# First score tile of self-attention: two key halves in one 256-column matmul, their sum finished by VectorE

## The edit

The high and low keys now lie in one buffer, one behind the other, so that one matmul can read the first 128 keys of both. In tile 0 the high queries meet both halves in one matmul of 256 columns: columns 0 to 127 of the bank hold the product with the high keys, columns 128 to 255 that with the low keys. The low queries times the high keys are then accumulated on columns 0 to 127. Tile 0 so has two matmuls where it had three. VectorE adds the second half and the mask into the buffer of probabilities, waits for that addition, and the custom instruction reads it in place of the mask. Tiles 1 to 3 are as they were.

```diff
-    kT = halves_of("kT", 88, 2, [P, S])
+    kT_both = plan.at("kT", 88, [P, 2, S], F32R)
+    kT = [kT_both[:, i, :] for i in range(2)]
...
+    masked = sem("first_masked")
...
         def scores():
-            for t in range(NT):
+            nc.tensor.matmul(s_bank[0][:, 0:2 * P].rearrange("p (k n) -> p k n", k=2), qT[0][:, 0:P], kT_both[:, :, 0:P],
+                             start=True, stop=False)
+            nc.tensor.matmul(s_bank[0][:, 0:P], qT[1][:, 0:P], kT[0][:, 0:P], start=False, stop=True).then_inc(scores_full, 1)
+            for t in range(1, NT):
                 for n, (qp, kp) in enumerate(SPLIT):
...
             for t in range(NT):
                 wait_apart(dve, k, scores_full, i * NT + (t + 1))
                 n = (t + 1) * P
+                rest = k.mask[:, S - n:S]
+                if t == 0:
+                    rest = probs[:, s_at[0]:s_at[0] + P]
+                    nc.vector.tensor_tensor(rest, s_bank[0][:, P:2 * P], k.mask[:, S - P:S], ALU.add).then_inc(masked, 1)
+                    wait_apart(dve, k, masked, i + 1)
                 nc.vector.tensor_tensor_reduce(
                     out=probs[:, s_at[t]:s_at[t] + n], in0=s_bank[t][:, 0:n],
-                    in1=k.mask[:, S - n:S], scale=-SCALE, scalar=3.0e38, op0=ALU.add, op1=ALU.min,
+                    in1=rest, scale=-SCALE, scalar=3.0e38, op0=ALU.add, op1=ALU.min,
                     accum_out=low[:, par, t:t + 1]).then_inc(logits_ready, 1)
```

## The computation

```python
def _L0_attn_ref(x, W_K, W_Q, W_V, W_O):
    k = jnp.einsum('ihd,bpd->biph', W_K, x)
    q = jnp.einsum('ihd,bpd->biph', W_Q, x)
    v = jnp.einsum('ihd,bpd->biph', W_V, x)
    scores = jnp.einsum('biph,biqh->biqp', k, q)
    mask = jnp.tril(jnp.ones((pos, pos), dtype=x.dtype))
    masked = scores * mask - jnp.float32(10000000000.0) * (1.0 - mask)
    attn = jax.nn.softmax(masked / jnp.sqrt(jnp.float32(d_head)), axis=-1)
    z = jnp.einsum('biqp,biph->biqh', attn, v)
    z_flat = jnp.transpose(z, (0, 2, 1, 3)).reshape(b, pos, -1)
    return jnp.einsum('df,bqf->bqd', W_O, z_flat)
```

## The kernel as it stood

| | before |
|---|---|
| median of 3 runs | 1461.12 us (1459.65 to 1461.98) |
| profiled execution | 1461.33 us, its span 1459.5 us |
| PE busy | 1416.3 us (97%) |
| DVE busy | 1086.8 us (74%) |
| ACT busy | 713.3 us (49%) |
| POOL busy | 624.9 us (43%) |
| DMA queue q1 | 53.4% of 16 engines |
| granted clock of TensorE | 0.992 |

### One profiled run, no edit

How to read it: one execution, slowest core, us unless ns; L and a number is a source line. 1 busy time by engine, 2 the same in 40 slices (tenths; PEclk the granted TensorE clock), 3 DMA queues, 4 the chain that set the end, 5 groups by cost and what they waited for, 6 DMA issues and landing times.

```text
span 1459.5 us, 23316 instructions
## 1 busy us (share of the span) xinstructions
PE 1416.3 (97%) x6912; PEld 1137.0 (78%) x6912; DVE 1086.8 (74%) x2346; ACT 713.3 (49%) x1528; POOL 624.9 (43%) x499
## 2 busy tenths in 40 slices
PE   7999999999999999999999999988999998999998
PEld 6788888888888888888888888867887774655665
DVE  4667676777777776767677777689989996698846
ACT  3444535354444444454545444547887873333333
POOL 1334434334253443443534425355655653344434
PEclk9999999999999999999999999999999999999999
DMA  6566666666666666666666666665556642101101
GB/s 182 150 181 180 190 162 181 169 185 177 174 174 184 167 175 180 180 190 162 185 175 180 179 175 183 197 171 151 131 142 164 185 124 95 37 1 65 37 29 58
DMA packets 210606, 219.33 MB, mean 150 GB/s; under 512 B 99712, under 2 KB 177536, under 8 KB 210560
## 3 DMA queue, kind: packets, MB, share of 16 engines
q1 hardware_dynamic: 209408, 218.24, 53.4%
q10 hardware_dynamic: 1152, 0.52, 0.2%
HBM read 128.98 MB, written 81.85 MB: 144 GB/s over the span
## 4 chain that ended last, share of the span: by engine, by line
PE 83%; DVE 9%; DMA 4%; ACT 2%; issue 1%; SPq 1%; POOL 1%; ACTq 0%; POOLq 0%; DVEq 0%
PE bank L517 35%; PE bank L555 11%; PE bank L524 8%; PE bank L542 8%; PE bank L1642 7%; PE bank L1630 6%; PE bank L1199 3%; PE bank L1153 2%; PE bank L1168 2%; DVE xneg_max L1303 1%; DVE xpT_lo L1310 1%; DMA xs<-rows_pair 1%; ACT xprobs L1241 1%; DVE acc L851 1%; DMA turned_scratch<-turned 1%
## 5 line engine op out<-in xcount | busy, mean ns | idle before, releaser
L662 ACT ACTIVATE probs<-probs,neg_max 128x128 f32<-128x128 f32 (+3 forms) x256 | 142.8, 559 | 356.9 <-DVE neg_max L791 349.6
L473 POOL TENSOR_TENSOR v_lo<-placed,v_hi 128x512 fp32r<-128x512 f32 x63 | 81.7, 1297 | 349.9 <-ACT v_hi L668 349.9
L475 POOL TENSOR_TENSOR pT_lo<-placed,pT_hi 128x1280 fp32r<-128x1280 f32 x63 | 186.3, 2957 | 0.0
L851 DVE SCALAR_TENSOR_TENSOR acc<-bank,prob_recip,acc 128x512 f32<-128x512 f32 x256 | 174.5, 745 | 4.9
L1598 POOL TENSOR_TENSOR prod_lo<-prod,prod_hi 128x512 fp32r<-128x512 f32 x64 | 85.1, 1329 | 137.3 <-ACT prod_hi L1680 137.3
L1092 POOL TENSOR_SCALAR xprobs<-xprobs,xprob_recip 128x512 f32<-128x512 f32 x128 | 87.3, 700 | 90.8 <-DVE xprob_recip L1314 90.8
L791 DVE CUSTOM_DVE_ANT_0 probs<-bank,mask 128x128 f32<-128x128 f32 (+3 forms) x256 | 117.2, 480 | 8.4
L766 DVE TENSOR_TENSOR qT_lo<-bank,qT_hi 128x512 fp32r<-128x512 f32 x64 | 44.2, 690 | 104.7 <-ACT qT_hi L650 104.7
L803 DVE STREAM_TRANSPOSE turned<-probs 128x256 f32<-128x256 f32 (+1 forms) x384 | 113.8, 361 | 0.0
L1642 PE MATMUL bank<-wdT_f32r,prod_hi 128*128 128x512 f32 x256 | 111.6, 436 | 0.8 <-POOL prod_lo L1598 0.6
L1241 ACT ACTIVATE xprobs<-bank,xneg_max 128x512 f32<-128x512 f32 x128 | 89.2, 697 | 42.3 <-DVE xneg_max L1303 40.6
(11 more groups left out here) (156 smaller groups left out, 3816.3 us busy)
## 6 DMA issues: line engine op xcount, KB each, us to landing
turned_scratch<-turned SPq DMA_DIRECT2D x64, 896.0 KB, 3.8
placed<-turned_scratch SPq DMA_DIRECT2D x252, 224.0 KB, 4.1
cp<-context_halves SPq DMA_DIRECT2D x64, 256.0 KB, 3.9
context_halves<-ctx_halves SPq DMA_DIRECT2D x16, 512.0 KB, 4.7
xs<-rows_pair SPq DMA_DIRECT2D x60, 128.0 KB, 3.7
acc<-in_x_dram SPq DMA_DIRECT2D x16, 256.0 KB, 4.4
rows<-in_L_attn_W_V_dram SPq DMA_DIRECT2D x64, 64.0 KB, 2.2
rows<-in_L_attn_W_O_dram SPq DMA_DIRECT2D x64, 64.0 KB, 2.7
```

The costliest lines, as they stand in the source:

```text
L475: nc.gpsimd.tensor_tensor(pT[par][1][:], landed_probs(landing), pT[par][0][:].bitcast(F32), ALU.subtract).then_inc(p_lo, 1)
L662: nc.scalar.activation(probs[:, cols], probs[:, cols], ACT.Exp, bias=low[:, par, t:t + 1], scale=-1.0, accum_out=total[:, par, t:t + 1]).t ...
L851: nc.vector.scalar_tensor_tensor(out=acc[:, b * NT + t, :], in0=s_bank[t][:], scalar=recip[:, b, t:t + 1], in1=acc[:, b * NT + t, :], op0= ...
```

## Expected

The prediction took TensorE to bound the self-attention steps. One short pair fewer, with another 0.01 us longer, saves 0.10 us in each of 64 items, 6.4 us, giving 1454.8 us (0.43% less), range 1452.5 to 1458.8 us.

## Measured

Run time stayed within half a per cent, down by 0.46%.

The changed kernel takes 1454.6 us (median of 6 runs, 1450.72 to 1456.05) against 1460.89 us for the kernel before (1459.31 to 1461.98), a ratio of 0.9954 with a 95% interval of 0.994 to 0.9969. That is 6.3 us or 0.43% less; the prediction was 1454.8 us.

What follows compares the result with a forecast made beforehand.

Steps and rivals of the forecast that it cites:

- TensorE bounds the kernel where the change acts: Self-attention steps: TensorE is busy 14.60 of 14.60 us at full clock, VectorE 10.51 us, so TensorE's matmul time counts.
- Short matmuls are paced by the pair and not by their columns: Tiles 0 and 1: weight load plus matmul sets the pace, 0.11 us at 128 columns, 0.12 us at 256.
- The weaker case: Tile 0: the wider matmul pays its extra 128 columns in full; 0.05 us saved per item, 3.2 us, giving 1457.9 us.
- VectorE's added operation and wait cost 0.3 to 0.45 us: VectorE in each item: a 128x128 operation out of PSUM, about 0.25 us, plus a wait for its end, estimated together.
- The delay ends in VectorE's idle time ahead of the low half of zT: VectorE idles 1.19 us there until ScalarE writes the high half; the added operation's delay should end in it.
- The strongest case to the slower side: Later probabilities or keys hold TensorE: 0.40 us per item against 0.10 saved, 19 us, giving 1480 us; chance of slower 0.05.
- The sum: Tiles 0 and 1 fall from 0.69 to 0.59 us, saving 0.10 us in each of 64 items, 6.4 us.

## Afterwards

### Why the prediction was right

The main cause: the change takes one short matmul with its weight load out of each of the 64 items, TensorE has no idle time in the steps, and each such pair costs 0.11 us. The measured step (the distance between the first score matmuls of two items) went from 14.79 to 14.68 us and the kernel from 1460.89 to 1454.6 us, 6.3 us less. With three matmuls put back in the first score tile (tile 0) and all the rest of the change left in place it took 1461.56 us, with a step of 14.79 us again.

- *TensorE bounds the kernel where the change acts.* Right. TensorE has no gap in a step, before (14.79 of 14.79 us) or after (14.68 of 14.68 us), at full clock. The 14.60 us that the prediction calls a step are a little less than one.
- *Short matmuls are paced by the pair and not by their columns: 0.11 us a pair at 128 columns, 0.12 us at 256.* Right, and this was the step that the sum hung on. Tile 0 streams 384 columns before and after, so a count of columns would have found no gain. Tiles 0 and 1 together were predicted to fall from 0.69 to 0.59 us and fell to 0.58 us. The two prices hold for that sum only: by the starts in the timeline tile 0 takes 0.28 us and tile 1 0.41 us before the change, where three times 0.11 and three times 0.12 would be 0.33 and 0.36. When the wide matmul was cut from 256 to 128 columns, the step did not get shorter (14.69 us).
- *The weaker case, in which the extra 128 columns are paid in full and 3.2 us are saved.* It did not come: tiles 0 and 1 take 0.58 us whether tile 0 streams 384 columns (256 and 128) or 256 (twice 128).
- *VectorE's added operation and wait cost 0.3 to 0.45 us.* It is 0.40 us, of which 0.25 us are the operation.
- *The delay ends in VectorE's idle time ahead of the low half of zT (the values times probabilities that the output weights are applied to).* Right in effect, incomplete in place: nearly half of it ended earlier, ahead of the low half of the keys. Against a kernel without the operation, the idle time ahead of the low keys is 8.0 us shorter and that ahead of zT 9.5 us, in 54 steps. Without the operation the kernel took 1454.97 us, the same. With the operation made three times the step is still 14.68 us; made nine times the delay comes through, at 15.78 us a step and 1529.45 us. A single operation so uses a third or less of the room in a step. The kernel with three took 1457.3 us, 2.7 us above the changed one, and that difference, which is not in the steps, is explained only in part.
- *The strongest case to the slower side: the later probabilities or keys hold TensorE after all.* It did not come with one operation. With nine, where TensorE does wait, it waits for neither: 29.5 us for the low half of zT and 25.3 us for the low half of the output weights, which GpSimd makes.
- *The sum.* 64 x 0.10 us = 6.4 us were predicted, 6.3 us measured. Part of that agreement is luck. (Taken from 1461.12 us they give 1454.7 us, where the prediction says 1454.8.) In the traces the steps are 0.107 us shorter (14.787 to 14.680 us on average), which makes 6.6 us over 62 of the 63 distances between the items, and the remaining one, near the start, is 0.4 us longer (16.36 us before, 16.75 us after). The total can't tell these figures apart: its interval allows 4.5 to 8.8 us, and the executions of one kernel lie 1.2 to 6.1 us apart.

The Trainium skill, page "TensorE: Matmul & The Clock Gate", section "LDWEIGHTS (loading the stationary operand)", puts a weight load at the number of its columns divided by 1.2, in ns; as an estimate from that figure, 128 columns take 107 ns. The trace agrees in so far as the weight loads of neighbouring short matmuls start 0.10 to 0.11 us apart. These are three of tile 0 and tile 1 in the kernel before:

```profile
438.06 0.19 PEld L524 LDWEIGHTS bank<-kT_lo,qT_hi 128*128 128x128 f32 x1
438.16 0.19 PEld L524 LDWEIGHTS bank<-kT_hi,qT_lo 128*128 128x128 f32 x1
438.27 0.19 PEld L524 LDWEIGHTS bank<-kT_hi,qT_hi 128*128 128x128 f32 x1
```

The record of a single load is 0.19 us long, and it overlaps the next one. No run here shows that the load, and not the issue of the two instructions, is what takes the 0.11 us. The Trainium skill, page "TensorE: Matmul & The Clock Gate", section "Back-to-back issue gap", gives about 81 ns for a matmul of 128 columns in a stream of pairs of load and matmul. Here it is 0.11 us, and the measurement decides.

### What to carry to other kernels

Where TensorE has no gap, look at the distance between the starts of neighbouring matmuls, for each width: here it is 0.11 us at 128 columns, 0.12 at 256 and 0.17 at 384. Joining two 128-column matmuls on the same stationary tile gave 0.11 us here, and joining two of 256 columns 0.01 us. What another engine has to do for it adds nothing to such a step as long as it ends in that engine's idle time before the next thing TensorE reads; the list of waits, with and without the extra work, shows how much is left. Judge a change of half a per cent by the length of a step as well as by the total, since the executions of one kernel here lie 1.2 to 6.1 us apart.

### What the runs showed of the hardware that was not expected

The first 128-column matmul behind a wider one is followed after only 0.06 us (438.05 to 438.11 before the change, 435.87 to 435.93 after it), the later ones of a row after 0.11 us. The 0.05 us are not saved, though. They come back at the next wider matmul: the first of 256 columns behind tile 0 is followed after 0.17 us (438.33 to 438.50), where the others of 256 columns take 0.12 us. So a single tile's share can't be read from these starts, and the sum over two tiles can.

At the end of the self-attention, TensorE is idle for 3.2 us ahead of 963 us both in the changed kernel (3.22 us) and in the one whose VectorE does its added operation three times (3.23 us), and for 3.1 us again ahead of 975 or 976 us. Behind the first of these gaps the matmuls of 512 columns run at the lower level of the clock, 1.2 GHz, with 0.43 us from start to start instead of 0.23 us: in the changed kernel from 963.98 to 966.97 us, in the other until 968.50 us. Behind the second gap the changed kernel stays at the upper level, and the other falls to the lower one until 978.89 us. First the changed kernel, then the other:

```profile
963.31 0.50 PE L560 MATMUL bank<-woT_hi,zT_hi 128*128 128x512 f32 x1 [3.22 <-DVE zT_lo L771]
...
963.98 0.63 PE L560 MATMUL bank<-woT_hi,zT_lo 128*128 128x512 f32 x1
964.41 0.63 PE L560 MATMUL bank<-woT_hi,zT_hi 128*128 128x512 f32 x1
...
975.17 0.50 PE L560 MATMUL bank<-woT_hi,zT_last_hi 128*128 128x512 f32 x1 [3.07 <-DVE zT_last_lo L771]
975.51 0.39 PE L560 MATMUL bank<-woT_lo,zT_last_hi 128*128 128x512 f32 x1
975.74 0.39 PE L560 MATMUL bank<-woT_hi,zT_last_lo 128*128 128x512 f32 x1
```

```profile
976.17 0.80 PE L560 MATMUL bank<-woT_hi,zT_last_hi 128*128 128x512 f32 x1 [3.06 <-DVE zT_last_lo L771]
976.76 0.63 PE L560 MATMUL bank<-woT_lo,zT_last_hi 128*128 128x512 f32 x1
977.19 0.63 PE L560 MATMUL bank<-woT_hi,zT_last_lo 128*128 128x512 f32 x1
```

The granted clock from 960 to 980 us was 0.91 in the kernel before, the changed one, the one with three matmuls again and the one without the addition, and 0.74 to 0.78 in the other three that kept a step of 14.7 us (two matmuls of 128 columns in tile 0, tile 1 joined too, and three additions). Their work ahead of the gaps is nearly the same, and each kernel met the lower clock for a different time. Such differences need not come from the kernel. In 17 further executions of the kernel before, the mean granted clock lay between 0.989 and 0.994; the three at 0.994 took 1457.98 to 1460.3 us and the three at 0.989 took 1461.91 to 1463.08 us. The Trainium skill, page "TensorE: Matmul & The Clock Gate", section "What's actually happening", says that the monitor which sets the clock runs free of the kernel's start, so that the cost varies from run to run. These executions agree in that the clock varies from one to the next; that the free-running monitor is the reason, no run here shows.
